# Order of gate groups and up products, and the residual of a block on ScalarE and GpSimd, in a macaron layer with product-key experts

### What is the reference?

```python
x = x + 0.5 * ffn(layernorm(x))
x = x + attention(layernorm(x))
x = x + 0.5 * ffn(layernorm(x))

def ffn(h):                       # 4 heads, 128 keys, top 8, 2048 experts
    q = (h @ w_queries.T).reshape(b, t, 2, heads, 32)
    sim = einsum('btphn,hkpn->pbthk', q, keys)
    sx, ix = top_k(sim[0], 8); sy, iy = top_k(sim[1], 8)
    scores, pos = top_k(sx[..., :, None] + sy[..., None, :], 8)   # of 64 pairs
    indices = (ix * 128 + iy) at pos
    ew = einsum('btd,bthkd->bthk', h, down_embed[indices])
    ew = silu(ew) * softmax(scores)
    experts = einsum('bthk,bthkd->btd', ew, up_embed[indices])
    return silu(h @ w_gate.T) * (h @ w_up.T) @ w_down.T + experts
```

### Which lines change?

The residual is no longer one VectorE instruction. ScalarE writes half of `acc` to a new SBUF tile `tail`, and GpSimd adds it to `x_all`. The up product of the next slot waits for ScalarE's copy (`acc_out`), and whoever reads `x_all` still waits for `res_d`, now raised by GpSimd. On TensorE the gate group of tile 2 stands in front of the up products of tile 1, and that of tile 3 in front of those of tile 2 and of the attention part's `mix_out` and `running_sums`. On ScalarE three calls are later (`mix_statistics`, `take_sum`) or earlier (`store_twice`) than before.

```diff
 # TensorE
             def experts_up(n, t, odd):
                 if t == 0:
-                    wait(pe, res_d, n)
+                    wait(pe, acc_out, n)
...
                     gates(n, 1)
                     experts_up(n, 0, odd)
                     experts_down(n, 2, odd)
-                    experts_up(n, 1, odd)
                 for m in mixed(n, 3):
                     turn_h(m)
                 if cur:
                     gates(n, 2)
+                    experts_up(n, 1, odd)
                     experts_down(n, 3, odd)
                 if second and n > -2:
                     turn(n + 2)
-                if cur:
-                    experts_up(n, 2, odd)
+                if cur:
+                    gates(n, 3)
                 for m in mixed(n, 3):
                     mix_out(m)
                 for m in mixed(n, 2):
                     running_sums(m)
-                if cur:
-                    gates(n, 3)
+                if cur:
+                    experts_up(n, 2, odd)
                 for m in mixed(n, 0):
                     turn_z(m)
 # ScalarE
+            def take_residual(n):
+                act.wait_ge(up_mm, 4 * n + 4)
+                wait(act, res_d, n)
+                act.activation(flat(tail), flat(acc[:]), ACT.Copy, scale=0.5).then_inc(acc_out, 1)
...
+                if n >= 1:
+                    take_residual(n - 1)
                 for m in mixed(n, 3):
                     take_y(m)
...
-                for m in mixed(n, 0):
-                    mix_statistics(m)
                 if cur:
                     take_down(n, 2)
                 for m in mixed(n, 3):
                     take_h(m)
+                for m in mixed(n, 0):
+                    mix_statistics(m)
...
-                for m in mixed(n, 2):
-                    take_sum(m)
                 if nxt:
                     act.wait_ge(tail_d, at(n + 1, "shifted"))
...
                     act.activation(table_one[:], ones[:, 0:1], ACT.Silu)
+                for m in mixed(n, 2):
+                    take_sum(m)
...
+                if nxt:
+                    store_twice(n + 1, 1 - odd)
                 for m in mixed(n, 0):
                     take_qkv(m)
-                if nxt:
-                    store_twice(n + 1, 1 - odd)
 # GpSimd
+            def residual(n):
+                pool.wait_ge(acc_out, n + 1)
+                xv = x_all[:, rows_of(order[n][1]), :]
+                pool.tensor_tensor(xv, xv, tail[:], ALU.add).then_inc(res_d, 1)
             def body(n, cur, nxt, second, odd):
+                if n >= 1:
+                    pool.wait_ge(hot_d, 4 * n + 2)
+                    residual(n - 1)
 # VectorE
-            def residual(n):
-                dve.wait_ge(up_mm, 4 * n + 4)
-                xv = x_all[:, rows_of(order[n][1]), :]
-                dve.scalar_tensor_tensor(xv, acc[:], 0.5, xv, ALU.mult, ALU.add).then_inc(res_d, 1)
...
                 if cur:
+                    if nxt:
+                        sims_there(n + 1, 1)
                     one_hot(n, 1, odd)
-                follows = n >= 1
-                if nxt and follows:
-                    sims_there(n + 1, 1)
-                if follows:
-                    residual(n - 1)
-                elif nxt:
+                if nxt and not cur:
                     wait_apart(dve, sim_out, 8 * (n + 1) + 4)
```

More of the change, by code:

```diff
@@ L85, in emit @@
         spread_2 = sb("spread_2", [P, TPB])
+        tail = sb("tail", [P, TPB, P])
         scaled = sb("scaled", [P, TPB, P])
@@ L180, in emit @@
         up_mm = sem("up_mm")
+        acc_out = sem("acc_out")
         res_d = sem("res_d")
@@ L820, in _ @@
             schedule(body)
+            take_residual(SLOTS - 1)
         @block.gpsimd
@@ L925, in _ @@
             schedule(body)
+            residual(SLOTS - 1)
         @block.vector
@@ L1271, in body @@
                     one_hot(n + 1, 0, 1 - odd)
-                if n == SLOTS - 1:
-                    residual(n)
             dve.wait_ge(key_hi, 2)
```

### What does the profiler show before the change?

One profiled execution on the slowest core, in us unless ns is written; L12 is line 12 of the kernel. 1 busy time (PEld: TensorE's weight loads), 2 busy tenths in 40 slices (PEclk: granted clock), 3 DMA queues, 4 the chain that ended last, 5 costly groups with the idle time before them and its releaser, 6 DMA issues.

```text
span 1747.7 us, 54514 instructions
## 1 busy us (share of the span) xinstructions
PE 1584.2 (91%) x21680; PEld 1418.0 (81%) x21680; DVE 1578.3 (90%) x6045; ACT 1038.6 (59%) x2820; POOL 364.9 (21%) x303
## 2 busy tenths in 40 slices
PE   3889999899999989899898998998989899899997
PEld 1778888897888888788797887887878798788887
DVE  5999999899998989989999988887888899999995
ACT  4556666565757646666665666666567655455441
POOL 3112211222021222202222112312330232011100
PEclk8999999999999999999999999999999999999999
DMA  5111110011110111111011110110111011110011
GB/s 168 26 26 26 27 26 12 16 26 26 26 32 3 25 32 26 32 26 26 8 26 32 26 32 2 26 32 1 26 32 26 2 32 32 32 26 19 22 32 38
DMA packets 34094, 48.59 MB, mean 28 GB/s; under 512 B 4528, under 2 KB 14896, under 8 KB 33712
## 3 DMA queue, kind: packets, MB, share of 16 engines
q1 hardware_dynamic: 33840, 45.11, 11.2%
HBM read 7.34 MB, written 4.19 MB: 7 GB/s over the span
## 4 chain that ended last, share of the span: by engine, by line
PE 45%; DVE 35%; ACT 10%; issue 6%; DMA 2%; SPq 1%; POOL 0%; ACTq 0%; DVEq 0%; POOLq 0%
PE acc L526 16%; DVE sg L1105 7%; PE gate L515 6%; DVE hot_b L1095 5%; DVE idx_y L960 4%; PE stream L491 3%; PE stream L429 2%; PE stream L492 2%; PE stream L493 2%; DVE idx_x L956 2%; DVE pos L986 2%; PE acc L530 2%; DVE vw L1076 2%; PE stream L442 2%; ACT unused L658 2%
## 5 line engine op out<-in xcount | busy, mean ns | idle before, releaser
L526 PE MATMUL acc<-upw,sg 128*128 128x128 f32 x4096 | 501.4, 282 | 24.2 <-DVE sg L1105 24.2
L526 PEld LDWEIGHTS acc<-upw,sg 128*128 128x128 f32 x4096 | 484.4, 197 | 33.7 <-DVE sg L1105 31.6
L610 ACT ACTIVATE sg<-stream 128x512 f32<-128x512 f32 x512 | 301.3, 596 | 198.5 <-PE stream L493 175.5
L1105 DVE TENSOR_TENSOR sg<-sg,gate 128x1024 f32<-128x1024 f32 x256 | 305.8, 1211 | 112.0 <-PE gate L515 112.0
L491 PE MATMUL stream<-xs,down 128*128 128x128 f16 x2048 | 356.3, 221 | 54.2 <-ACT sg L610 33.9
L493 PE MATMUL stream<-xs,down 128*128 128x128 f16 x2048 | 356.1, 221 | 0.0
L492 PE MATMUL stream<-xs,down 128*128 128x128 f16 x2048 | 356.1, 221 | 0.0
L515 PEld LDWEIGHTS gate<-vbd,hot_b 128*128 128x128 f16 x8192 | 260.1, 99 | 53.4 <-DMA vbd<-vw 45.6
L515 PE MATMUL gate<-vbd,hot_b 128*128 128x64 f16 x8192 | 268.4, 194 | 37.4 <-DMA vbd<-vw 23.6
L1095 DVE TENSOR_TENSOR hot_b<-iota_b,b 128x4096 f16<-128x4096 f16 x128 | 289.7, 2284 | 0.0
L491 PEld LDWEIGHTS stream<-xs,down 128*128 128x128 f16 x2048 | 202.2, 99 | 71.9 <-ACT sg L610 36.6
(11 more groups left out here) (145 smaller groups left out, 2707.6 us busy)
## 6 DMA issues: line engine op xcount, KB each, us to landing
vbd<-vw SPq DMA_DIRECT2D x128, 192.0 KB, 3.8
vbd<-vw SPq DMA_DIRECT2D x128, 64.0 KB, 2.0
out<-x_all SPq DMA_DIRECT2D x16, 256.0 KB, 3.5
sg<-down_t SPq DMA_DIRECT2D x1, 1024.0 KB, 8.3
x_all<-x SPq DMA_DIRECT2D x1, 512.0 KB, 4.6
sg<-w_gu_t SPq DMA_DIRECT2D x1, 256.0 KB, 6.3
w_qkv<-w_qkv_t SPq DMA_DIRECT2D x1, 192.0 KB, 2.8
sg<-w_queries SPq DMA_DIRECT2D x1, 128.0 KB, 4.0
```

The source lines that it names most:

```text
L526: pe.matmul(acc[:, t, :], sg[:, t % 2, a, :], upw[:, a, :], start=(a == 0), stop=False)
L610: act.activation(sg[:, t % 2, 4 * j:4 * j + 4, :].rearrange("p a t -> p (a t)"), bank(f"down {t}", m, j), ACT.Silu).then_inc(dn_out, 1)
L1105: dve.tensor_tensor(s, s, g, ALU.mult).then_inc(sg_d, 1)
```

### How fast was the old version?

| | |
|---|---|
| time, median of 3 | 1746.75 us |
| profiled execution: time, span | 1749.66 us, 1747.7 us |
| busy, TensorE matmul | 1584.2 us (91%) |
| busy, VectorE | 1578.3 us (90%) |
| busy, ScalarE | 1038.6 us (59%) |
| busy, GpSimd | 364.9 us (21%) |
| chain that ended last | TensorE 45%, VectorE 35%, ScalarE 10%, issue 6% |
| mean of one GpSimd float32 addition 128x512 (L841) | 1040 ns |
| mean of one `hot_b` operation (L1095) | 2284 ns |
| mean of one `sg` product on VectorE (L1105) | 1211 ns |
| granted TensorE clock, mean | 0.979 |

### What was predicted before the run?

Neither TensorE nor VectorE was taken to have slack by itself, with TensorE's 128 us of short waits as the ceiling for reordering. Sum: 1746.75 - 38 + 1 = about 1710 us, range 1682 to 1738 us.

### Did it help?

New time over old: 0.9313, so faster.

The changed kernel takes 1627.03 us (median of 4 runs, 1626.3 to 1627.66) against 1747.58 us for the kernel before (4 runs); the ratio is 0.9313, with a 95% interval of 0.9297 to 0.9329. That is 120.6 us less, over three times the 37 us that were forecast, and outside the range.

A forecast was written before the change was run, and what follows sets the result against it.

The forecast's parts named there:

- the 37 us that were forecast: Whole kernel: net gain from 38 us of TensorE idle time removed, less about 1 us added at the end.
- The residual takes 0.60 us of VectorE in 31 slots, 19 us: Head of a slot on VectorE: moving the residual to ScalarE and GpSimd frees 0.60 us per slot, 19 us over 31 slots.
- 1 us was forecast: End of the kernel: the last residual passes two engines, about 1 us longer.
- VectorE waits for the gate groups, 112 us in all: VectorE waits behind up products queued on TensorE; with gate groups first, the 112 us of waits mostly vanish.
- The wait of 2.40 us that the prediction read: VectorE's wait for tile 2's gate group, put down to 16 up products of tile 1 (about 4.1 us) queued in front.
- Later statistics on ScalarE shorten part of the 33.9 us: TensorE waits 33.9 us for its banks; later statistics on ScalarE shorten part of that, with no separate size given.
- TensorE can't go under its own work: VectorE could gain 131 us, but TensorE's own work limits it; where TensorE bounds slots, only its remaining gaps close.
- of its 128 us of idle time somewhat under a third goes: TensorE over the stretches shown: 128 us of short waits is the ceiling, of which 38 us was taken as gain.
- the deferred up products delay the running sums: Slower case, chance of slower 0.08: deferred up products on TensorE delay running sums and the next slot's down groups.
- ScalarE's additional copy holds the banks: Slower case, chance of slower 0.08: ScalarE's extra 0.6 us holds stream banks at each slot's head, 32 x 0.6 = 19 us.
- GpSimd's addition slows VectorE: Slower case, chance of slower 0.08: GpSimd's residual addition slows VectorE, with no separate size given.
- about 1760 us: Whole kernel in the slower case, with no waits saved: about 1760 us; chance of slower 0.08.

### Why was the prediction wrong?

**The main cause.** The time fell because TensorE stopped waiting, above all in the slots that hold attention stages (a slot is the pass of one block of four tiles through the feed-forward part; there are 32). Two reorderings did it, of comparable weight: ScalarE's order alone brought 70.0 us, TensorE's order alone 53.5 us, both together 116.5 us of the 120.6. Within ScalarE's order the largest piece is the place of the attention part's statistics: put back in front of the Silu of tile 2, they alone cost 43.6 us. TensorE's order was not taken apart further.

This is how the trace of the kernel before shows it. ScalarE in a slot with attention stage 0, the one that holds the statistics (start us, us, what):

```profile
1055.02 0.29 ACT L668 ACTIVATE scaled<-x_all 128x128 f32<-128x128 f32 x1
...
1057.97 0.19 ACT L676 ACTIVATE ve<-mix_spread 128x4 f32<-128x4 f32 x1
1058.06 1.55 ACT L610 ACTIVATE sg<-stream 128x512 f32<-128x512 f32 x3
```

TensorE of the same kernel at the same time:

```profile
1056.20 0.22 PE L493 MATMUL stream<-xs,down 128*128 128x128 f16 x1
1058.69 0.23 PE L491 MATMUL stream<-xs,down 128*128 128x128 f16 x1 [2.28 <-ACT sg L610]
```

The three banks `stream` were full with the down products of tile 2, and ScalarE, which had to empty them, was at work for 3 us (1055.02 to 1058.06) on statistics that stood in front of the Silu in its program. In the changed kernel the same block comes after the Silu:

```profile
1050.53 2.55 ACT L612 ACTIVATE sg<-stream 128x512 f32<-128x512 f32 x4
1052.97 0.58 ACT L760 COPY flipped<-stream 128x512 f32<-128x512 f32 x1
1053.43 0.32 ACT L676 ACTIVATE scaled<-x_all 128x128 f32<-128x128 f32 x1
...
1056.40 0.19 ACT L684 ACTIVATE ve<-mix_spread 128x4 f32<-128x4 f32 x1
1059.62 2.55 ACT L612 ACTIVATE sg<-stream 128x512 f32<-128x512 f32 x4 [3.03 <-PE stream L495]
```

It now fits into a stretch in which ScalarE waits anyway, and 3.03 us are left over. The Trainium skill (PSUM — Partial Sum Buffer, "Engine vs sequencer instructions") says that ScalarE's queue is strictly first in, first out; the trace agrees, with the Silu at 1058.06 behind statistics that it didn't need.

**Point by point.**

- *The residual takes 0.60 us of VectorE in 31 slots, 19 us.* The length was right (VectorE's busy time fell by 21 us), its worth was not: moved alone it brought 7.6 us, on top of both orders 4.3 us. Slots 2 to 14 with even number took 47.8 us on average before and 47.9 after: where TensorE bounds a slot, a free VectorE brings nothing. At the end of the kernel the way through two engines was 1.9 us longer, where 1 us was forecast: the last up product ended 3.5 us before the end of the span before (1744.2 of 1747.7) and 5.4 us before it now (1620.4 of 1625.8).
- *VectorE waits for the gate groups, 112 us in all, because up products are queued in front of them; with the groups first these waits mostly vanish.* The result was right: 30.9 us are left, and 9.8 us with TensorE's order alone. The reason given was right in part only. The wait of 2.40 us that the prediction read came behind a gap of 2.27 us in which TensorE itself waited for the Silu, and where there was no such gap the wait was 0.43 us. ScalarE's order alone, with the up products still in front, cut the 112.0 us to 63.6. So part of these waits and the 33.9 us of the next point had one cause, the Silu that came late. TensorE and VectorE of the changed kernel in one slot:

```profile
1052.72 2.03 PE L517 MATMUL gate<-vbd,hot_b 128*128 128x64 f16 x64
1054.59 3.82 PE L528 MATMUL acc<-upw,sg 128*128 128x128 f32 x32
```

```profile
1056.71 0.85 DVE L967 MAX8 top_y<-sim 128x8 f32<-128x128 f32 x4
1057.48 1.20 DVE L1125 TENSOR_TENSOR sg<-sg,gate 128x1024 f32<-128x1024 f32 x1
1060.87 1.20 DVE L1125 TENSOR_TENSOR sg<-sg,gate 128x1024 f32<-128x1024 f32 x1
```

  The gates are in PSUM 2.7 us before VectorE asks for them (54.75 against 57.48), where in the kernel before it had waited 2.40 us. The wait of the up products for VectorE's product, 24.2 us before, is gone too: the up products that now fill the time had their operands already.
- *Later statistics on ScalarE shorten part of the 33.9 us.* The mechanism was right, but it was given one sentence and no term of its own in the sum. It was worth 43.6 us, more than the whole forecast gain. The 33.9 us are only TensorE's own idle time; VectorE was delayed behind such gaps (2.40 us behind the one of 2.27), and in some slots a stretch at half clock followed. The copy of the running sums in front of the exponentials, for which ScalarE waited 79.0 us before and 30.1 us with TensorE's order alone, was not priced either; put back into the changed kernel, it costs 12.7 us.
- *TensorE can't go under its own work, and of its 128 us of idle time somewhat under a third goes.* This is the step that failed. The share was a guess without a row: of the 128.0 us in these stretches 88.6 went, over two thirds and not under one. Nor were the 128 us a ceiling, because the busy time fell as well (next point). The idle time is the sum of a few named waits (159.7 of 163.5 us over the whole span), each listed with the engine that ended it. The larger ones that a new order could reach were the Silu 33.9, VectorE's product in front of the up products 24.2, `flipped` 14.5, VectorE's product in front of the gates 10.4, `y` 6.1 and `x_all` 5.7 us. After, these are absent, absent, 1.4, 5.5, absent and absent. Of 94.8 us, 87.9 went. TensorE's idle time over the whole span fell by 88.8 us, from 163.5 to 74.7. A smaller wait grew: the down products' for `x_all`, from 3.3 to 6.0 us.
- *The busy time of TensorE stays.* The prediction assumed so without saying it ("TensorE can't go under its own work"), and it fell by 33.1 us for the same 21680 matmuls. The granted clock has two levels, 1.2 and 2.4 GHz; a mean of 0.979 over 1747.7 us means 36.7 us lost to the lower level, one of 0.989 over 1625.8 us means 17.9. So up to 18.8 us of the fall is clock, by this estimate. It goes with the gaps: with ScalarE's order alone the mean is 0.990, with TensorE's order alone 0.981, and with the statistics put back 0.984. The other 14 us go with TensorE's order: with it alone busy time fell by 14.7 us, of which the clock gives 4.5; with ScalarE's order alone it fell by 22.6 us, of which the clock gives 20. The cause of this rest is not shown. It may lie in how the last matmul ahead of a gap is counted: a down product counts as 0.22 us busy though the next starts 0.056 us later, and TensorE's waits fell from 111 to 40 in number, which by this estimate is some 12 us.
- *On the other side: the deferred up products delay the running sums, ScalarE's additional copy holds the banks, GpSimd's addition slows VectorE, about 1760 us.* (Its own terms, 1746.75 and 19 us, give 1766.) The first is a misreading of the change, since the running sums now stand in front of the up products of tile 2: ScalarE's wait for them fell from 79.0 to 30.1 us with TensorE's order alone. The second didn't show: the 0.60 us copy runs in time that ScalarE had. The third showed, but small. The maxima kept their median of 276 ns, but the additions of `prior` on GpSimd now come later and run beside a `hot_b` operation in eight slots; these operations took 2.45 to 2.47 us, where the median is 2.28, two of the additions took 3.46 us together instead of 1.54, and a last `hot_b` operation beside GpSimd's product `act_g` took 3.77 us. The mean of all 128 is 2304 ns, against 2280 with both new orders and the residual on VectorE, some 3 us in sum.

### What carries over to other kernels?

When two engines are each 90% busy, price a reordering by the list of waits of the engine with the most work, wait by wait, and ask of each whether the new order removes it; don't take a flat share of the idle time. Before you put a wait down to the instructions queued in front, look whether the engine waited for had itself stood idle just before: here a wait of 2.40 us stood behind a gap of 2.27, and was 0.43 us where there was no gap. Look above all at what a little-used engine has in its queue in front of the instruction that empties a PSUM bank: here some 3 us of early statistics in each of 16 slots, on an engine that was 59% busy, cost 43.6 us. Taking work off an engine is worth only what it is in those stretches that this engine bounds, here 7.6 of 19 us.

### What did the hardware show?

A gap on TensorE can cost more than its own length. After a gap of 2.28 us (at 1056.41 to 1058.69 us, in which TensorE waited for ScalarE's Silu), the kernel before ran at half clock. Busy time by stretch (length, TensorE, weight load, VectorE, ScalarE, GpSimd, clock, DMA):

```profile
1056.00:1059.00 3.00, 0.72 (x13) 0.55 (x11) 3.00 (x18) 2.97 (x14) 2.86 (x4) 0.99 0.00 0
1059.00:1062.00 3.00, 3.00 (x20) 3.00 (x18) 3.00 (x9) 1.21 (x3) 3.00 (x1) 0.50 0.00 0
```

Matmuls of 128 columns that had started 0.056 us apart then start 0.107 us apart (1059.14, 1059.25, 1059.35, 1059.46), and the float32 ones of the up product last up to 523 ns instead of 275. The 3 us at a granted clock of 0.50 lost 1.5 us, on top of the 2.28. The Trainium skill (TensorE: Matmul & The Clock Gate, "Wait — 56ns, not 53.3ns?") gives 55.6 and 106.7 ns from start to start at the two levels; the trace agrees. The drop doesn't follow every gap: after one of 2.27 us in another slot, the granted clock stayed at 1.00:

```profile
839.00:842.00 3.00, 1.13 (x21) 0.96 (x18) 3.00 (x18) 2.97 (x19) 2.86 (x3) 1.00 0.00 0
842.00:845.00 3.00, 2.59 (x29) 2.60 (x30) 3.00 (x6) 1.89 (x4) 0.70 (x2) 1.00 0.00 0
```

What tells the two apart was not tried. In the changed kernel the gaps behind the Silu are gone, and from 400 to 1400 us the granted clock is 1.00 in every stretch of 50 us, though a gap of 2.19 us, ended by a DMA, is left there:

```profile
497.49 2.04 PE L517 MATMUL gate<-vbd,hot_b 128*128 128x64 f16 x64 [2.19 <-DMA vbd<-vw]
```
